# Down products of the experts in three f32r passes, with the gate product in PSUM

## The diff under test

The down weights of all eight pairs are split into a high and a low f32r part in the preparation, and a down product becomes three f32r passes. The other operand is split for this in each pair: GpSimd now multiplies silu by the routing weights ahead of the gate, VectorE multiplies by the up product into one PSUM bank, `product`; ScalarE copies it as the high part, and VectorE subtracts that from the bank for the low part. The order on VectorE is gate, some router work, low part, some router work, next gate. Several router tiles move to PSUM (score, choice, logit, total), choice is written twice, and the copy of the eight maxima is replaced by a fill of the other four. TensorE waits for the gate of two pairs before ahead of the up product alone, and no longer ahead of the gate product, except in pair 1. The output transpose uses another bank, and GpSimd's layer norm work stands behind other pairs. WHOLE is empty, so the branches for a pair in FP32 aren't taken.

```diff
-        wd = sb("wd", [P, NP, E], FP32)
+        WHOLE = ()
+        SPLIT = [p for p in range(NP) if p not in WHOLE]
+        wd_high = sb("wd_high", [P, NP, E], F32R)
+        wd_low = sb("wd_low", [P, NP, E], F32R)
+        wd = sb("wd", [P, max(1, len(WHOLE)), E], FP32)
+        product_high = [sb(f"product_high{n}", [P, TOK], F32R) for n in range(3)]
+        product_low = [sb(f"product_low{n}", [P, TOK], F32R) for n in range(3)]
-        logit = sb("logit", [P, NT, NE], FP32)
-        sigma_below = sb("sigma_below", [P, NT, NE], FP32)
-        score = sb("score", [P, NT, NE], FP32)
-        choice = sb("choice", [P, NT, NE], FP32)
+        choice_copy = sb("choice_copy", [P, NT, NE], FP32)
-        top8 = sb("top8", [P, NT, 8], FP32)
-        total = sb("total", [P, NT], FP32)
-        gated = [probs[n][:, :] for n in (2, 3)]
+        weighted = [probs[n][:, :] for n in (2, 3)]
...
+        product = ps_b[:, :]
         ROUTE = NT * 2 * NE
+        score = ps_a[:, 0:NT * NE].rearrange("p (t n) -> p t n", t=NT)
+        choice = ps_a[:, NT * NE:2 * NT * NE].rearrange("p (t n) -> p t n", t=NT)
         silu_below = ps_a[:, ROUTE:ROUTE + NT * NE].rearrange("p (t n) -> p t n", t=NT)
         masked = ps_a[:, ROUTE + NT * NE:ROUTE + 2 * NT * NE].rearrange("p (t n) -> p t n", t=NT)
         exceeds = ps_a[:, ROUTE + 2 * NT * NE:ROUTE + 3 * NT * NE].rearrange("p (t g e) -> p t g e", t=NT, g=4)
         reaches = ps_a[:, ROUTE + 3 * NT * NE:ROUTE + 4 * NT * NE].rearrange("p (t g e) -> p t g e", t=NT, g=4)
+        SPARE = ROUTE + 4 * NT * NE + NT * 4
+        logit = ps_a[:, SPARE:SPARE + NT * NE].rearrange("p (t n) -> p t n", t=NT)
+        total = ps_a[:, SPARE + NT * NE:SPARE + NT * NE + NT]
         rival = ps_a[:, ROUTE + 4 * NT * NE:ROUTE + 4 * NT * NE + NT * 4].rearrange("p (t g) -> p t g", t=NT)
...
         WEIGHT_BANKS.append((("x", 2), TOK))
+        BANK_OF_X = {1: 4, 2: len(WEIGHT_BANKS) - 1}
+        WEIGHT_BANKS += [(("down", n), 4 * P) for n in range(0, NP, 4)]
         N_SPLIT = len(WEIGHT_BANKS)
-        WEIGHT_BANKS += [(("down", n), 4 * P) for n in range(0, NP, 4)]
         WEIGHT_BANKS += [(("sh_down",), E)]
-        BANK_OF_X = {1: 4, 2: N_SPLIT - 1}
...
+                n = (NP + 1) * d + p
                 if p % (NP // 2) == 0:
                     pool.wait_ge(spread_loaded[d % 2][p // (NP // 2)], 32 * (d // 2 + 1))
-                pool.wait_ge(gated_ready, (NP + 1) * d + p + 1)
-                after(pool, down_done, (NP + 1) * d + p - 2)
-                nc.gpsimd.tensor_tensor(inter[p % 3], gated[p % 2], spread[d % 2][:, p, :], ALU.mult
-                                        ).then_inc(inter_ready, 1)
+                pool.wait_ge(silu_ready, n + 1)
+                after(pool, gated_ready, n - 1 if p >= 2 else n - 2)
+                nc.gpsimd.tensor_tensor(weighted[p % 2], silu[n % 2], spread[d % 2][:, p, :], ALU.mult
+                                        ).then_inc(weighted_ready, 1)
...
                     weigh(d, p)
-                    if p == 1 and more:
+                    if p == 0 and d > 0:
+                        scale_weight(d + 1)
+                    if p == 2 and more:
                         inverse_deviation(STEPS + d + 3)
-                    if p == 2 and more:
+                    if p == 4 and more:
                         centre(STEPS + d + 3)
-                    if p == 3 and more:
+                    if p == 7 and more:
                         normalise(STEPS + d + 3)
-                scale_weight(d + 2)
...
                 act.wait_ge(g_done, n + 1)
-                after(act, gated_ready, n - 1)
+                before = n - 2
+                if before >= 0 and before % (NP + 1) < NP:
+                    act.wait_ge(weighted_ready, NP * (before // (NP + 1)) + before % (NP + 1) + 1)
+                elif before >= 0:
+                    act.wait_ge(gated_ready, before + 1)
                 rows = slice(0, P) if p < NP else slice(0, I)
                 nc.scalar.activation(silu[n % 2][rows, :], ps_max[n % 2][rows, :], ACT.Silu).then_inc(silu_ready, 1)
+
+            def high_product(d, p):
+
+                if p not in SPLIT:
+                    return
+                n = (NP + 1) * d + p
+                act.wait_ge(gated_ready, n + 1)
+                after(act, down_done, n - 2)
+                nc.scalar.copy(product_high[p % 3][:, :], product).then_inc(product_high_ready, 1)
...
                     silus(d, p)
+                    if p > 0:
+                        high_product(d, p - 1)
                     if p == 2 and d > 0:
...
                 dve.wait_ge(route_dve, DVE_OPS * d + 3)
-                tt(sigma_below[:, :, :], silu_below, inverse[:, :, :], ALU.mult).then_inc(route_dve, 1)
+                tt(silu_below, silu_below, inverse[:, :, :], ALU.mult).then_inc(route_dve, 1)
                 dve.wait_ge(route_dve, DVE_OPS * d + 4)
                 nc.vector.scalar_tensor_tensor(out=score[:, :, :], in0=tanh_over[:, :, :], scalar=1.0,
-                                               in1=sigma_below[:, :, :], op0=ALU.add, op1=ALU.mult
+                                               in1=silu_below, op0=ALU.add, op1=ALU.mult
                                                ).then_inc(score_done, 1)
                 dve.wait_ge(score_done, d + 1)
-                nc.vector.scalar_tensor_tensor(out=choice[:, :, :], in0=score[:, :, :], scalar=UNIT,
-                                               in1=bias[:, :].unsqueeze(1).to_broadcast([P, NT, NE]),
-                                               op0=ALU.mult, op1=ALU.add).then_inc(route_dve, 1)
+                for dst in (choice, choice_copy):
+                    last = nc.vector.scalar_tensor_tensor(out=dst[:, :, :], in0=score[:, :, :], scalar=UNIT,
+                                                          in1=bias[:, :].unsqueeze(1).to_broadcast([P, NT, NE]),
+                                                          op0=ALU.mult, op1=ALU.add)
+                last.then_inc(route_dve, 1)
             def sum_pairs(d):
-                e4 = choice[:, :, :].rearrange(g4, g=4)
+                e4, copy4 = (c[:, :, :].rearrange(g4, g=4) for c in (choice, choice_copy))
                 dve.wait_ge(route_dve, DVE_OPS * d + 5)
                 for at, shift in ((0, 1), (3, 2), (5, 3)):
-                    tt(pair_sums[:, :, at:at + 4 - shift], e4[:, :, 0:4 - shift], e4[:, :, shift:4], ALU.add
+                    tt(pair_sums[:, :, at:at + 4 - shift], e4[:, :, 0:4 - shift], copy4[:, :, shift:4], ALU.add
                        ).then_inc(route_dve, 1)
...
                 for t in range(NT):
-                    last = nc.vector.max(top8[:, t, :], masked0[:, t, 0:NE])
+                    last = nc.vector.max(needles[:, t, :], masked0[:, t, 0:NE])
                 last.then_inc(route_dve, 1)
             def mark_best(d):
                 dve.wait_ge(route_dve, DVE_OPS * d + 18)
-                nc.vector.tensor_copy(needles[:, :, 0:TOPK], top8[:, :, 0:TOPK]).then_inc(route_dve, 1)
+                nc.vector.tensor_scalar(needles[:, :, TOPK:8], masked[:, :, 0:8 - TOPK], 0.0, FILLER, ALU.mult, ALU.add
+                                        ).then_inc(route_dve, 1)
                 dve.wait_ge(route_dve, DVE_OPS * d + 19)
...
                 n = (NP + 1) * d + p
-                dve.wait_ge(silu_ready, n + 1)
+                dve.wait_ge(weighted_ready, NP * d + p + 1)
                 dve.wait_ge(u_done, NP * d + p + 1)
-                after(dve, inter_ready, NP * d + p - 1)
-                tt(gated[p % 2], silu[n % 2], ps_sc[n % 2][:, :], ALU.mult).then_inc(gated_ready, 1)
+                if p in SPLIT:
+                    after(dve, product_low_ready, len(SPLIT) * d + SPLIT.index(p))
+                    dst = product
+                else:
+                    after(dve, down_done, n - 2)
+                    dst = inter[p % 3]
+                tt(dst, weighted[p % 2], ps_sc[n % 2][:, :], ALU.mult).then_inc(gated_ready, 1)
+
+            def low_product(d, p):
+
+                if p not in SPLIT:
+                    return
+                dve.wait_ge(product_high_ready, len(SPLIT) * d + SPLIT.index(p) + 1)
+                tt(product_low[p % 3][:, :], product, product_high[p % 3][:, :].bitcast(FP32), ALU.subtract).then_inc(product_low_ready, 1)
...
                 after(dve, stored[p], 16 * (d // 2))
-                nc.vector.tensor_tensor(result[p][:, :, :], ps_b[:, :].rearrange("p (t e) -> p t e", t=NT),
+                nc.vector.tensor_tensor(result[p][:, :, :], ps_att[:, :].rearrange("p (t e) -> p t e", t=NT),
                                         xres[p][:, :, :], ALU.add).then_inc(result_ready, 1)
...
                 normalise(now, 1)
+                split_weight(8)
+                split_weight(9)
                 for stage in (choices, sum_pairs, sum_groups, compare_groups, count_wins):
...
                     tile_statistics(STEPS + d + 3, 0)
```

(61 more changed lines are left out.)

## What the kernel has to compute

```python
logits = x_flat @ gate_w.T
scores = sigmoid(logits); scores_for_choice = scores + e_bias
# groups of 4 experts: the sum of the best two ranks a group, the best 2 of 4 groups stay
# best 4 experts of those; weights are their scores / sum * 2.5
g = einsum('th,eih->eti', x, gate_proj)
u = einsum('th,eih->eti', x, up_proj)
inter = silu(g) * u
expert_out = einsum('eti,ehi->eth', inter, down_proj)
y = sum over the 4 chosen of expert_out * topk_weight
shared_out = (silu(x @ shared_gate_w.T) * (x @ shared_up_w.T)) @ shared_down_w.T
out = x_before_norm + y + shared_out
```

## Baseline

| what | before |
|---|---|
| time, median of 3 (lowest to highest) | 743.19 us (742.71 to 747.5) |
| time of the profiled execution | 743.32 us |
| its span | 741.6 us |
| first gate product of the feed-forward part | 389.6 us |
| one feed-forward step, from one shared down product to the next (417.08, 438.85) | 21.77 us |
| 560 to 580 us: PE busy, granted TensorE clock | 20.00 of 20.00 us, 1.00 |
| 560 to 580 us: DVE, ACT, POOL busy | 16.49, 6.13, 12.62 us |
| FP32 down products, records (each product has two) | 256, 592 ns mean |

### One profiled run, no edit

The page is one execution under the profiler, slowest core; times in us unless marked ns, Lnnn a source line. Parts: engine busy times, 40 slices in busy tenths (PEclk is TensorE's granted clock), DMA queues, the critical chain, the costliest instruction groups (busy, mean ns, idle before and its releaser), DMA issues.

```text
span 741.6 us, 21044 instructions
## 1 busy us (share of the span) xinstructions
PE 698.1 (94%) x8179; PEld 463.6 (63%) x8179; DVE 567.7 (77%) x1633; ACT 355.7 (48%) x724; POOL 299.0 (40%) x320
## 2 busy tenths in 40 slices
PE   4598999999999999999779999999999999999997
PEld 3365666666666666666557666666666666666664
DVE  6676788877788788878678888888888888887632
ACT  4266666766676676677662333233333223233221
POOL 4222112222221121222216665656666566665543
PEclk9599999999999999999989999999999999999999
DMA  2145322233232223333117744666544566644440
GB/s 88 60 121 148 98 66 93 73 103 97 96 99 93 75 75 91 104 103 90 60 30 184 179 121 120 145 158 158 118 120 121 119 156 159 145 109 97 115 111 28
DMA packets 70002, 80.18 MB, mean 108 GB/s; under 512 B 16352, under 2 KB 44272, under 8 KB 69872
## 3 DMA queue, kind: packets, MB, share of 16 engines
q1 hardware_dynamic: 69904, 78.85, 40.3%
HBM read 61.00 MB, written 17.56 MB: 106 GB/s over the span
## 4 chain that ended last, share of the span: by engine, by line
PE 83%; ACT 6%; DVE 5%; issue 3%; DMA 2%; SPq 1%; ACTq 0%; DVEq 0%
PE ps_c L1603 14%; PE ps_att L1406 8%; PE ps_sc L1380 7%; PE ps_max L1592 5%; PE ps_sc L1354 4%; PE ps_max L1335 4%; PE ps_max L1594 4%; PE ps_max L1593 4%; ACT probs L704 4%; PE ps_sc L1594 4%; PE ps_sc L1593 4%; PE ps_sc L1592 4%; PE ps_a L1293 3%; PE ps_c L1606 2%; PE ps_b L1286 2%
## 5 line engine op out<-in xcount | busy, mean ns | idle before, releaser
L639 POOL TENSOR_TENSOR probs<-probs,stacks 128x512 f32<-128x512 f32 x128 | 164.6, 1287 | 117.8 <-DVE probs L1140 76.8
L796 ACT ACTIVATE probs<-ps_max 128x512 f32<-128x512 f32 x144 | 86.0, 597 | 223.5 <-PE ps_max L1594 221.9
L901 DVE TENSOR_REDUCE chunkmax<-ps_max 128x30 f32<-128x960 f32 (+1 forms) x125 | 148.0, 1184 | 44.3 <-PE ps_max L1311 44.3
L704 ACT ACTIVATE probs<-ps_sc 128x512 f32<-128x512 f32 x256 | 138.9, 596 | 50.8 <-PE ps_sc L1354 49.8
L1140 DVE TENSOR_TENSOR probs<-probs,ps_sc 128x512 f32<-128x512 f32 x128 | 87.3, 682 | 59.1 <-ACT probs L796 28.4
L1603 PE MATMUL ps_c<-probs,wd 128*128 128x512 f32 x256 | 130.4, 592 | 0.0
L1592 PE MATMUL ps_max<-xh,whigh 128*128 128x512 f32 x144 | 94.6, 657 | 1.6 <-DVE x L953 1.3
L557 POOL TENSOR_TENSOR xres<-xin,cvec 128x512 f32<-128x512 f32 x16 | 20.6, 1287 | 178.4 <-issue 163.1
L1380 PE MATMUL ps_sc<-stacks 32*64 32x192 f16 (+2 forms) x2048 | 64.1, 232 | 17.6 <-DMA stacks<-max_scratch 5.4
L1406 PE MATMUL ps_att<-probs,stacks 128*32 128x192 f32 (+1 forms) x1536 | 70.6, 318 | 0.0
L1380 PEld LDWEIGHTS ps_sc<-stacks 32*64 32x64 f16 x2048 | 36.6, 105 | 52.7 <-ACT probs L704 29.4
(11 more groups left out here) (162 smaller groups left out, 1216.0 us busy)
## 6 DMA issues: line engine op xcount, KB each, us to landing
stacks<-weight_scratch SPq DMA_DIRECT2D x64, 512.0 KB, 8.2
stacks<-qk_scratch SPq DMA_DIRECT2D x48, 256.0 KB, 3.4
qk_scratch<-hl SPq DMA_DIRECT2D x32, 256.0 KB, 2.6
xin<-in_L_attn_x_dram SPq DMA_DIRECT2D x16, 256.0 KB, 2.9
x_scratch<-x SPq DMA_DIRECT2D x16, 256.0 KB, 2.2
xin<-x_scratch SPq DMA_DIRECT2D x16, 256.0 KB, 5.8
xres<-x_scratch SPq DMA_DIRECT2D x16, 256.0 KB, 6.3
out_dram<-result SPq DMA_DIRECT2D x16, 256.0 KB, 5.8
```

Of the source, the lines that this page charges most:

```text
L639: nc.gpsimd.tensor_tensor(inter[p % 3], gated[p % 2], spread[d % 2][:, p, :], ALU.mult).then_inc(inter_ready, 1)
L704: nc.scalar.activation(dst[:, :], ps_sc[s][:, 0:dst.shape[1]], ACT.Exp, scale=SCALE).then_inc(probs_ready, 1)
L796: nc.scalar.activation(silu[n % 2][rows, :], ps_max[n % 2][rows, :], ACT.Silu).then_inc(silu_ready, 1)
L901: nc.vector.tensor_reduce(chunkmax[:, 2 * pair:2 * pair + 2, at:at + CHUNKS[h]], max_banks(d, u)[:, :, 0:BANK_COLS[h]].rearrange("p m (n k ...
```

## Measured

The kernel now needs 1.0% more time.

The changed kernel takes 749.59 us (746.58 to 753.25, 18 runs) where the one before took 741.21 us (738.31 to 747.5, 18 runs): a ratio of 1.0104, with a 95% interval of 1.0085 to 1.0122. The prediction was 742 us; its own sum, 2 to 3 us less than the 743.19 us of before, gives 740 to 741.

A forecast was written before the change was run, and what follows sets the result against it. TensorE alone would end near 720 us, but VectorE's chain was taken to hold steps at 21.7 us, near the 21.77 before. No change in 14 steps and 2 to 3 us less in all gave 742 us, range 725 to 757.

The forecast's parts named there:

- its own sum: Whole kernel: no change in 14 steps, last two save about 1.5 us each, preparation and last product add about 1.
- VectorE's chain: Feed-forward step: gate, copy, subtraction over one PSUM bank, plus router work behind the subtraction, low x and shared gate; 21.7 us.
- The prediction's other side: Feed-forward steps: router work fits ScalarE's gap better, VectorE's chain falls to 21.0 us per step, kernel 731 us.
- the sum of their terms: Per pair: about 2.17 us plus router work behind the subtraction, such as join 0.4 or residual 0.6, less 0.1 overlap each.
- The chain of one pair: One PSUM bank: gate 0.68, ScalarE's copy about 0.60, subtraction 0.69, with start delays 0.03 and 0.15; about 2.17 us.
- TensorE's saving: Down products: three f32r passes at 0.69 us replace 0.88, saving 0.19 per product, 1.5 per step, 24 over 128 products.
- The last two steps: End of the feed-forward part: no router work there, so they save about 1.5 us each.
- The operations on tiles in PSUM: Router work on VectorE: with score and choice copies in PSUM, the chosen product falls from 1.27 to about 0.22 us.
- The price of an FP32 down product: TensorE, feed-forward part: a pair repeats every 2.26 us, six passes take about 1.38, so an FP32 down product costs 0.88.

## Afterwards

### Why the prediction was wrong

**The main cause.** The kernel became 1.04% slower because TensorE now stands still for 1.05 us in each of the 13 full steps (those with router work), for VectorE's gate of the shared expert (its multiplication of silu by the up product). Without this wait the kernel is faster than before, so it is what turned a gain into a loss. That gate reads the bank into which pair 1 of the next step is to be written. It is the last operation of VectorE's step, and VectorE's step became longer by eight subtractions, so it now comes late (with the subtractions left out, TensorE no longer waited for it). With the shared gate made to read another bank (its up product then is missing from the result), TensorE not held by it and VectorE's order unchanged, the kernel took 733.96 us and a step 21.14 us in place of 22.23. With the shared gate moved into VectorE's idle gap in pair 7 it took 731.84 us, a ratio of 0.9854 (0.9795 to 0.9913) to the kernel before. So a full step came about as follows, in us: 21.75 before; 20.41 with the three passes, no subtraction and no other wait of TensorE; 20.93 with the later layer norm; 21.14 with the subtraction on VectorE; 22.23 with TensorE held.

**Where TensorE was held, the loss came back to VectorE.** The prediction took VectorE's chain as running freely and only added up what stands in it: 21.7 us per step. This is the step that failed, by 0.5 us: it had no wait of TensorE for the shared gate, and the step took 22.23 us. Without that wait the same work of VectorE ran in 21.14 us, so the sum was at once too high for a free chain and too low for the held one. The prediction's other side, 21.0 us per step and 731 us, is near what the kernel does once TensorE isn't held. The chain has a second loop: shared gate, TensorE's gate product of pair 1, silu, GpSimd's multiplication by the routing weights (the weighing), gate of pair 1. ScalarE's order closes it further, since the copy of a pair stands behind the silu of the next. Pairs 0 to 2 took 1.05 us longer than the sum of their terms. Pairs 3 to 5 took 0.5 us less (2.26, 2.55 and 2.34 us against 2.47, 2.67 and 2.52 in the terms), which hid half of the miss: that the total was only 0.5 us off is luck.

**The chain of one pair was right.** Gate, copy and subtraction over one bank were forecast at about 2.17 us (the terms add up to 2.15). In the last step, where no router work stands between them, the gates follow each other by just that (timeline of VectorE after):

```profile
714.82 0.70 DVE L1179 TENSOR_TENSOR ps_b<-probs,ps_sc 128x512 f32<-128x512 f32 x1
716.17 0.69 DVE L1186 TENSOR_TENSOR product_low<-ps_b,product_high 128x512 fp32r<-128x512 f32 x1 [0.65 <-ACT product_high L825]
716.99 0.70 DVE L1179 TENSOR_TENSOR ps_b<-probs,ps_sc 128x512 f32<-128x512 f32 x1
```

The parts were off, though: ScalarE's copy runs from 715.55 to 716.14 us, so VectorE follows it after 0.03 us and not after 0.15, and the missing 0.13 us stands between the subtraction (to 716.86) and the next gate. That this part is hidden where router work follows the subtraction would explain most of what pairs 3 to 5 are shorter by; no run tests it.

And the chain was given too large a share of the step. Beyond the 20.93 us that TensorE takes without the subtraction it costs 0.2 us per step (21.14), and with the shared gate in the gap of pair 7 nothing to speak of (20.96). These 20.93 us still hold a wait for the layer norm (below). No run had the subtraction without that wait, so how far VectorE's chain would let a step fall below 20.93 us isn't shown.

**TensorE's saving was mis-sized.** The prediction expected 0.19 us per product and 1.5 us per step. With VectorE's subtraction left out, and TensorE's work unchanged, a step took 20.93 us against 21.75 before: 0.82 us. One product saved 0.17 us (pairs repeat every 2.09 us, not 2.07, against 2.26), which makes 1.36 per step. The rest went into a wait that the change itself brought: the last operation of GpSimd's layer norm moved behind its multiplication by the routing weights of pair 7, and TensorE's transposes wait for it. Placed behind that of pair 6, in the kernel without the subtraction, the step fell to 20.41 us, 1.34 below the step of before. The prediction had no term for that move.

**The last two steps gave nothing.** They were to save 1.5 us each, and took 39.80 us for both, as before. TensorE's wait for the shared gate stands there too (0.51 us at 719.90 us in the trace after). With TensorE not held, the two took 37.76 us.

**The operations on tiles in PSUM became as short as expected.** The mean of the chosen product (picked by score) fell from 1201 to 221 ns, and that of choice (score plus bias) from 1181 to 232 ns, with a second write of 213. The step didn't gain by it: with these tiles in place and the down products in FP32 it took 21.94 us against 21.75 before. The long ones of before end with GpSimd's operation that ran beside them: choice ran from 573.43 to 574.63 us and the weighing from 573.23 to 574.54; the chosen product to 563.02, the weighing to 562.93. The Trainium skill, page "SBUF — State Buffer", section "SBUF: two separate sides", says that a VectorE operation with two SBUF inputs and a GpSimd operation that reads SBUF take turns at a shared port pair, which one of them holds for a whole instruction. The trace agrees, and the 0.2 us with one input in PSUM bear it out.

**The price of an FP32 down product was right.** The rows of before gave 0.88 us, about four times the 0.22 to 0.23 us between passes. The Trainium skill, page "FP8 and Floating Point Precision", section "TensorE Precision Notes", counts four passes for true FP32; the spacing agrees. With the pair of 2.09 us after, the price comes to 0.87. The trace shows two records for each product.

### What to carry to other kernels

When work is added to an engine, look not only at its sum but at the last operation of its round, and at which engine's next round waits for the bank that it reads. Put that operation into a gap early: here one operation in another place was worth 18 us, and turned a loss of 1% into a gain of 1.5%. If one engine's copy stands behind its next input in program order, a late input delays both, so a hold goes around the loop.

### What the runs showed of the hardware that was not expected

- The time ahead of the feed-forward part varies by more than the effect in question, also between kernels that differ only behind it. Its first gate product starts at 384.4 to 395.4 us in the eight profiled executions. The latest is the one, with the shared gate ahead of the shares, that has a granted clock of 0.79 and 0.61 between 350 and 380 us, where the kernel before has 1.00 and 0.77. But the run with all down products in FP32 has 0.78 and 0.76 there and starts at 389.9 us, as the kernel before does, so the clock of these windows alone doesn't give the start. Ahead of these windows, from 335 to 350 us, the latest one and the kernel before both have 1.00 with TensorE busy for 14.54 of 15 us. For a change in the later part, the step measured in the trace is the sharper number. Why the clock was lower in these executions stays open.
- VectorE's copy of 128x16 elements from SBUF to SBUF took 1063 ns in the mean, with GpSimd at work beside it. A fill of the same shape that reads PSUM and writes SBUF took 164 ns. Only one operand is read in both.
